# Expert tiles: the down projection three slots behind the up projection, two buffers on each side of the transposing DMA

## What was changed

`L_DOWN` goes from 2 to 3. On TensorE, ScalarE, VectorE and GpSimd everything that belongs to a tile's down projection (the matmuls, the scaling of y, `dest`, the scatter) moves one slot later, and `LAST` grows by one slot. `L_HT`, by which SyncE issues the transpose of h, stays at 2. So does the number of buffers in `hh` and `hT`, and with it SyncE's wait `need(sp, s.down, r, k - 1)`, which holds the transpose of h of tile k until the down projection of tile k-2 is done.

```diff
-    L_HT, L_DOWN, AHEAD = 2, 2, 3
+    L_HT, L_DOWN, AHEAD = 2, 3, 3
     LAST = NT + L_DOWN
     ROUNDS = NT // R
```

## The program it belongs to

```python
def _L0_ffn_ref(x, gate_w, w1, w2, w3):          # HIDDEN 256, FFN 512, E 8, TOP_K 2
    xf = x.reshape(-1, input_shape[-1])          # 2048 tokens
    probs = jax.nn.softmax((xf @ gate_w.T).astype(jnp.float32), axis=-1)
    weights, selected = jax.lax.top_k(probs, TOP_K)
    weights = weights / weights.sum(axis=-1, keepdims=True)
    onehot = jax.nn.one_hot(selected, E, dtype=x.dtype)
    cw = jnp.einsum('tk,tke->te', weights, onehot)
    for e in range(E):
        g = jax.nn.silu(xf @ w1[e].T)
        u = xf @ w3[e].T
        y = g * u @ w2[e].T
        out = out + cw[:, e:e + 1] * y
    return out.reshape(input_shape)

x = x + _L0_xattn_ref(_layernorm(x), ctx_2048, ...)
x = x + _L0_ffn_ref(_layernorm(x), gate_w, w1, w2, w3)
```

## Where the time went without the edit

| | |
|---|---|
| time, median of 3 | 1040.32 us (1039.34 to 1042.93) |
| profiled execution, its own time | 1042.44 us |
| its span | 1040.5 us, granted clock 0.97 |
| busy, share of the span | PE 89%, DVE 84%, ACT 80%, POOL 55% |
| PE idle-to-busy in tenths, 40 slices | 1569999999999999999999999999998738899990 |
| transposes in 900 to 1000 us | 25 of x and 25 of h, on SyncE's queue |

### Profiler output for the unedited kernel

How to read it: one execution, slowest core, us unless ns; L and a number is a source line. 1 busy time by engine, 2 the same in 40 slices (tenths; PEclk the granted TensorE clock), 3 DMA queues, 4 the chain that set the end, 5 groups by cost and what they waited for, 6 DMA issues and landing times.

```text
span 1040.5 us, 22893 instructions
## 1 busy us (share of the span) xinstructions
PE 921.8 (89%) x6344; PEld 691.6 (66%) x6345; DVE 876.4 (84%) x2284; ACT 830.8 (80%) x2270; POOL 571.9 (55%) x491
## 2 busy tenths in 40 slices
PE   1569999999999999999999999999998738899990
PEld 0247787778787777777787877777777614555550
DVE  6999999998999999999989999999989888333334
ACT  4689999999898989999998989899988466334340
POOL 3665565666666565656666565756565228632321
PEclk9789999999999999999999999999999959999996
DMA  9600030000000000000000000000006757777768
GB/s 350 269 1 1 4 150 2 16 11 5 11 5 10 5 15 0 15 0 15 10 5 10 5 10 5 15 0 15 0 32 186 183 145 141 155 161 166 159 146 267
DMA packets 93736, 70.28 MB, mean 68 GB/s; under 512 B 65680, under 2 KB 87952, under 8 KB 91888
## 3 DMA queue, kind: packets, MB, share of 16 engines
q1 hardware_dynamic: 83584, 54.26, 19.2%
q0 software_dynamic: 3408, 9.34, 3.1%
q10 hardware_dynamic: 6704, 6.20, 2.1%
HBM read 43.01 MB, written 15.53 MB: 56 GB/s over the span
## 4 chain that ended last, share of the span: by engine, by line
PE 50%; issue 20%; POOL 14%; DVE 9%; DMA 4%; ACT 1%; SPq 1%; POOLq 0%; ACTq 0%; DVEq 0%
PE ps_qkv L367 8%; PE ps_s L349 6%; POOL sfac L945 6%; PE ps_o L411 6%; PE ps_y L399 6%; PE ps_qkv L1110 5%; PE ps_pT L386 3%; PE ps_qT L426 3%; POOL rows L901 3%; POOL pp L937 3%; PE ps_qT L1110 2%; PE ps_s L1123 2%; PE ps_o L1123 2%; PE ps_pT L1110 2%; PE ps_qkv L377 2%
## 5 line engine op out<-in xcount | busy, mean ns | idle before, releaser
L945 POOL TENSOR_TENSOR sfac<-svar,neghalf 128x6 f32<-128x6 f32 x128 | 253.5, 1981 | 179.4 <-DVE svar L751 179.4
L367 PE MATMUL ps_qkv<-w_parts,xsq 128*128 128x512 f16 (+1 forms) x1024 | 194.5, 335 | 23.3 <-DVE w_parts L604 16.9
L532 ACT ACTIVATE pp<-ps_s,nmax 128x128 f32<-128x128 f32 x512 | 185.0, 402 | 17.4 <-DVE nmax L734 14.2
L937 POOL TENSOR_TENSOR pp<-pp,rinv 128x512 f32<-128x512 f32 x128 | 133.9, 1046 | 102.1 <-DVE rinv L730 101.7
L367 PEld LDWEIGHTS ps_qkv<-w_parts,xsq 128*128 128x128 bf16 x1024 | 102.0, 100 | 81.2 <-issue 29.3
L349 PE MATMUL ps_s<-qkT 128*128 128x128 f32 x1024 | 137.0, 277 | 0.0
L399 PE MATMUL ps_y<-wp_parts,catq 128*128 128x256 f16 x1024 | 132.7, 273 | 2.4 <-DVE catq L796 2.4
L411 PE MATMUL ps_o<-pT,vv 128*128 128x256 f32 x512 | 131.7, 380 | 0.0
L560 ACT ACTIVATE qkT<-ps_qT,lnq 128x512 f32<-128x512 f32 x128 | 105.5, 824 | 27.5 <-PE ps_kT L426 27.4
L349 PEld LDWEIGHTS ps_s<-qkT 128*128 128x128 f32 x1024 | 126.1, 194 | 0.1
L756 DVE TENSOR_TENSOR work<-work,sfac 128x768 f32<-128x768 f32 x128 | 122.8, 960 | 0.0
(11 more groups left out here) (196 smaller groups left out, 1834.7 us busy)
## 6 DMA issues: line engine op xcount, KB each, us to landing
w_parts<-in_wunit SPq DMA_DIRECT2D x7, 1024.0 KB, 10.7
qkT<-rows ACTq DMA_DIRECT2D x39, 129.0 KB, 2.6
w_parts<-in_wup SPq DMA_DIRECT2D x4, 1024.0 KB, 4.8
wp_parts<-in_wpunit SPq DMA_DIRECT2D x7, 512.0 KB, 15.9
rows<-in_pads SPq DMA_DIRECT2D x8, 387.0 KB, 9.2
w_raw<-in_wup SPq DMA_DIRECT2D x3, 1024.0 KB, 6.2
ctx_raw<-in_ctxT SPq DMA_DIRECT2D x16, 128.0 KB, 2.1
w_raw<-ybuf SPq DMA_DIRECT2D x8, 256.0 KB, 4.7
```

What stands on the lines that cost most here:

```text
L367: last = nc.tensor.matmul(dst, xq[:, version, c, :], wt[:, u, c, lo:lo + w], start=(c == 0 and half == 0), stop=(c == KC - 1 and half == 1))
L532: last = nc.scalar.activation(pp[:, k % 2, j, :], ps_s[:, j * P:(j + 1) * P], ACT.Exp, bias=nmax[:, k % 2, j:j + 1], scale=1.0, accum_out= ...
L937: nc.gpsimd.tensor_tensor(pp[:, k % 2, :, :], pp[:, k % 2, :, :], rinv[:, k % 2, :].unsqueeze(2).to_broadcast([P, UH, P]), ALU.mult).then_ ...
L945: nc.gpsimd.tensor_tensor(sfac[:, k % 2, :], svar[:, :], neghalf[:, :], ALU.pow).then_inc(s.fac, 1)
```

## Measured

Slower: a run takes 1.2% more time than it did.

The kernel after takes 1054.07 us (median of 4 runs, 1050.56 to 1056.97), against 1041.22 us for the kernel before in the same comparison (4 runs, 1039.34 to 1042.93): a ratio of 1.0122, 95% interval 1.0097 to 1.0146. It is slower by about 12.9 us. The profiled execution has a span of 1051.6 us, 11.1 more than the 1040.5 of before.

The account below looks back on a forecast made before the run. TensorE was taken to set the expert stage's pace, with held-back x transposes now lengthening its slots: +19 us from about 34 slots, less some 2 us gained early, sum +17 us, giving 1057 us, range 1045 to 1066.

Parts of the forecast that it names:

- the main mechanism: SyncE's queue, expert stage: h transpose waits until 945.09 instead of 942.26, holding back x; TensorE starts at 950.2, not 949.05.
- The term of the loop: Expert slots: h transpose, x transpose, next start; two slots take 9.2 us instead of 8.14, so each loses 0.55 us.
- The count: Expert stage: about 34 of the 39 slots run in the slowed state, +19 us in all.
- The early gain: Start of expert stage: TensorE's first wait for hT can be covered by up(2), worth some 2 us.
- The step that failed: Expert stage: TensorE sets the pace, busy 19.64 of 20 us, one slot of up and down projection taking 4.07 us.
- The strongest way to no loss: x transpose lands in 2.75 us, issue gap hidden, loop about 4.1 us: 1038 us; chances faster 0.06, within 0.3% 0.07.

## Looking back

### Why the prediction held, and what it missed

**The direction and the main mechanism held.** The forecast was that the transpose of h, which waits for a free half of `hT`, would now wait until the end of slot k+1, that SyncE's in-order queue would hold the x transpose of tile k+3 behind it, and that TensorE would wait for x. The trace after shows just that: a down projection ends at 950.34, h is issued at 950.41, x at 951.74 and lands at 954.74, the up projection starts at 954.87, and ten of eighteen slots from 900 to 980 us end in a wait for x, 5.1 us together, where there was none. Forecast 1057 us, measured 1054.07 us; forecast +17 us, measured +12.9 us. That the time came so near is in part luck. The forecast had 19 us from longer slots and the trace shows 7.9, while the forecast gain of 2 us didn't last, and the slots would have been almost as long (4.30 us) without the wait that the forecast was about.

**The main cause of the slower time** is the wait for a free half of `hT`, which moved to the end of the slot when the down projection moved and the buffers did not. SyncE stood 31.6 us for down projections from 900 to 980 us, where it stood 10.8 before. With four buffers for `hT`, and nothing else changed, it stood for none, the kernel took 1038.5 us in place of 1054.1, and a slot 4.02 us in place of 4.36. With the h transpose held one down projection longer still, TensorE stood idle for 4.1 us in every slot and the kernel took 1260.5 us.

**The term of the loop was too large.** A slot was to lose 0.55 us, from 4.07 to 4.62, with an x transpose that lands after 3.5 us. It landed after 3.0 us, and the slot that closes the loop is 3.9 us of matmuls and not 4.07, so two slots take 0.1 + 1.3 + 3.0 + 0.2 + 3.9 = 8.5 us and one 4.25; measured 4.36 against 4.04, +0.32 us. The count was too large too: 34 slots were named, and the loss that lasted is that of the 26 slots from tile 12 to tile 38, 7.9 us together.

**The early gain came and went.** A gain of 2 us was forecast from an up projection that covers TensorE's first wait for h. Tile 4 did start 2.0 us earlier from tile 0 on (15.8 us in place of 17.8), but tile 12 started at 54.0 us after tile 0, as before (54.1). The gain went mostly in the next slot: from tile 4 to tile 5 it took 5.9 us in place of 4.5, as TensorE waited 1.80 us for an x transpose that was issued behind an h transpose held until the end of a down projection. So the held x transpose, which the forecast had only behind the early gain, took most of that gain back. With the x transpose put ahead of the h transpose tile 12 started 4.7 us earlier, with four buffers 3.3 us.

**The step that failed: what sets the slot when x is in time.** The prediction took it for TensorE's matmuls, so without the held x transpose the slots ought to have gone back to 4.05 us. They did not. With the x transpose issued ahead of the h transpose TensorE waited for no transpose, the kernel took 1045.2 us, and the slots were still 4.30 us. The matmuls of a slot need 3.90 us. TensorE's sequencer, which reads the engine's instructions in order and hands them over, needs longer in most slots. It also loads two numbers from SBUF in each slot, the expert of the tile in the up projection and of the one in the down projection. In the kernel before, its time for a slot without these two loads is 3.11 to 3.16 us in two of four slots and 3.35 to 3.43 us in the two around the turn of its loop, 3.27 us on average. So two undisturbed loads of 0.30 us just fit into 3.90 on average and slower ones don't. In the kernel after, with the h transpose issued at the end of the down projection, the load for the down projection falls about 1.1 us behind that issue (0.9 to 1.6 us in 22 of 23 slots, where before 24 of 25 began within 0.4 us of an issue, just behind it or just ahead of the next), and takes 0.59 us on average in place of 0.32. The load for the up projection gains only 0.12 us, 0.37 in place of 0.49. With the x transpose ahead the two loads took 1.01 us together where they took 0.81 before, which is 0.20 of the 0.26 us that a slot gained. With the x transpose ahead and the second load taken out, the slots were 3.90 us and the kernel took 1034.9 us. As that run takes out a whole load, it shows that the sequencer set those slots; that the growth of the loads is the reason is read from the traces.

**The two effects don't add.** The late x transpose alone (the kernel after with the load for the down projection taken out) kept the slots at 4.34 us and the kernel at 1050.6 us; the slow loads alone (the kernel after with the x transpose put ahead) kept them at 4.30 us and the kernel at 1045.2 us. Both end at the same place, the start of the next up projection, and the later one counts. Both come from the same wait, which is why four buffers remove both. That is also why a prediction with one of them came out near the right time.

**The strongest way to no loss** was an x transpose that lands in 2.75 us and an issue gap that is hidden. Neither happened: the landing was 3.0 us at the median and the second issue came 1.32 us after the first. Its sum was off too: the 4.1 us that it gives are 0.05 + 1.33 + 2.75, with the gap still in; with the gap hidden and the 0.2 us to start they are 3.0.

**Open.** Of the 12.9 us, the expert part of the profiled executions holds 8.3 us, and 2.8 us lie ahead of it, in code that both kernels share. The traces of other kernels with the same attention part began their expert part between 850.6 and 852.3 us, the one of the kernel after at 853.2; this is taken for scatter of single executions, but it wasn't measured apart. That leaves 1.8 us of the difference of the medians that no trace places. Why the loads of the expert number took longer is open as well.

### What to carry to other kernels

When a stage is moved back by a slot, count every buffer between it and its producer again: a wait for a free buffer moves with the consumer, and in an in-order queue it holds everything behind it, here a transfer of another stage that was needed sooner. Ask of each entry of such a queue which one will wait longest at its head; putting the other first helped where that one hardly waited itself (at a lag of three it stood 1.4 us in 80 for its rows, and the order gave back 9 us of 13; at a lag of two it stood 32.0 us, and the order cost 9). And where a busy engine shows short "issue" gaps at the same place in each slot, read its sequencer: a register load there can be the limit, and its time is to be read anew in each kernel, as it ran from 0.30 to 1.00 us here.

### What the hardware showed that was not expected

- A load of one number from SBUF to a register of TensorE's sequencer takes 0.30 us when undisturbed and up to 1.00 us otherwise. Taken over five kernels (before, after, the x transpose ahead at a lag of three and of two, four buffers), loads that began 2.5 us or more after the last issue of a transpose took 0.30 us on average, those that began 1.0 to 1.25 us after one 0.58 us, and those within the first 0.75 us 0.42 to 0.49 us. This is no rule: with h held one down projection longer, ten loads that began 5.5 to 6.0 us after the last issue took 0.43 us on average, and with the x transpose ahead and one load in a slot all 25 took 0.56 to 0.85 us. What slows the load was not tested. The Trainium skill, "DMA: Bandwidth & Descriptors", section "Latency and other measured facts", gives a floor of about 600 ns for such a load; here the shortest was 296 ns, and the measurement decides.
- The sequencer runs ahead of TensorE, and a slow load shows only when that lead is gone. The load for the down projection began 0.9 to 1.1 us after the start of the up projection, while TensorE worked off matmuls already handed over. By the Trainium skill, "Perfetto Trace Analysis", section "Sequencer Loop", the sequencer pushes engine instructions into a queue and executes control instructions itself, and the trace agrees: with the x transpose ahead TensorE had no gap at the load itself, but one of 0.15 to 0.39 us at the end of each slot (905 to 1000 us).
- Idle times of up to 1.3 us between slots, in the kernel after and in the one with the x transpose ahead at a lag of two, left the granted clock at 1.00 from 900 to 1000 us. With idle times of 4.1 us in each slot it was 0.71 to 0.83, and in about every second slot six matmuls right after the idle time took 2.74 us in place of 1.47, which is the level of 1.2 in place of 2.4 GHz. A slot of 10.2 us was then 4.1 us of idle time and 6.1 us of matmuls that need 3.9 us at the full clock.
